# Another order of the units of groups 0 to 3 on three engines of a mixture-of-experts kernel

### What is the reference?

```python
h = (x - mu) * rsqrt(var + 1e-05) * ln_g + ln_b               # over the 128 values
h_norm = (h - h.mean(1)) * rsqrt(h.var(1) + 1e-08)            # over the 32 tokens of a sample
hyp = relu(subj_emb[ids] @ hyp_w1 + hyp_b1) @ hyp_w2 + hyp_b2
sty = relu(hyp @ sty_w1 + sty_b1) @ sty_w2 + sty_b2           # gamma, beta = halves of sty
h = h_norm * (softplus(gamma) + 1e-08)[:, None, :] + beta[:, None, :]
probs = softmax(h.reshape(-1, 128) @ router_w)                # 4096 tokens, 8 experts
gates, idx = top_k(probs, 2);  gates = gates / gates.sum(-1)
hid = relu(einsum('nd,edf->nef', h, exp_w1) + exp_b1)         # 512 wide
eout = einsum('nef,efd->ned', hid, exp_w2) + exp_b2
out = x + sum over the two chosen experts of gate * eout
```

### What does the change do?

The orders of units on TensorE, ScalarE and VectorE are lists in text. The change rewrites the beginning of the three lists; the order of everything behind it, and GpSimd's list, stay. No unit is added, removed or altered. In the new lists a unit of group 0 stands ahead of units of later groups where its inputs allow, and so in turn for groups 1, 2 and 3.

```diff
-PE_ORDER = """
-hp0 hp1 hp2 hp3 tr0 hp4 tr1 lg0 bk0 tr2 bk1 ps0 tr3 lg1 ps1 bk2 lg2 ps2 bk3 lg3 tr4 ps3 tu0 tu1 fa0 tu2 fb0 fa1 tu3 lg4 fb1 sp0
+PE_ORDER = """hp0 hp1 hp2 hp3 tr0 hp4 tr1 lg0 bk0 tr2 ps0 lg1 bk1 ps1 tr3 lg2 bk2 ps2 lg3 bk3 ps3 tr4 tu0 tu1 fa0 tu2 fb0 fa1 tu3 lg4 fb1 sp0
...
-ACT_ORDER = """
-hs1 sd0 hs2 sd1 za0 hs3 tb0 za1 so0 sq0 tb1 sd2 sd3 sd4 sx0 sq1 sx1 za2 za3 rw0 rw1 sq2 sx2 sq3 rw2 sx3 rw3 za4 sq4 sx4 ev0 sd5
+ACT_ORDER = """hs1 sd0 hs2 za0 sd1 hs3 tb0 so0 sq0 tb1 sd2 sx0 za1 za2 sq1 rw0 sx1 sd3 sq2 za3 rw1 sx2 sq3 rw2 sx3 sd4 rw3 za4 sq4 sx4 ev0 sd5
...
-DVE_ORDER = """
-oh0 hs0 st0 st1 rs0 st2 rs1 st3 ce0 st4 gm0 vt0 ce1 mx0 vt1 rs2 rs3 mx1 ch0 ce2 pl0 vt2 ce3 ch1 mx2 pl1 vt3 li0 ch2 mx3 pl2 wc0
-wc1 wc2 wc3 rs4 ch3 ce4 pl3 vt4 st5 mx4 wc4 rs5 li1 yb0 wc5 wc6 yb1 ch4 yb2 wc7 ce5 yb3 wc8 pl4 yb4 wc9 vt5 wc10 yb5 st6 yb6 wc11
+DVE_ORDER = """oh0 hs0 st0 rs0 st1 st2 rs1 ce0 gm0 vt0 mx0 rs2 ce1 ch0 vt1 pl0 mx1 st3 ce2 rs3 ch1 vt2 pl1 mx2 li0 st4 ce3 ch2 vt3 pl2 mx3 ch3
+rs4 wc0 pl3 wc1 wc2 wc3 ce4 vt4 st5 mx4 wc4 rs5 li1 yb0 wc5 wc6 yb1 ch4 yb2 wc7 ce5 yb3 wc8 pl4 yb4 wc9 vt5 wc10 yb5 st6 yb6 wc11
```

### What does the profiler show before the change?

The page is one execution under the profiler, slowest core; times in us unless marked ns, Lnnn a source line. Parts: engine busy times, 40 slices in busy tenths (PEclk is TensorE's granted clock), DMA queues, the critical chain, the costliest instruction groups (busy, mean ns, idle before and its releaser), DMA issues.

```text
span 257.6 us, 6256 instructions
## 1 busy us (share of the span) xinstructions
PE 184.4 (72%) x1380; PEld 170.8 (66%) x1380; DVE 144.3 (56%) x599; ACT 142.5 (55%) x472; POOL 137.4 (53%) x155
## 2 busy tenths in 40 slices
PE   2516754227997967979797797999999999992000
PEld 1314653226996866969796787999999999991000
DVE  4799897584286666865456723434333343310696
ACT  2856410323665576764568545756666576660581
POOL 4000377777707745764775777777776445363000
PEclk9999999999999999999999999999999999998555
DMA  4999411134124411112441123345421011000996
GB/s 116 266 370 305 124 56 48 53 86 114 51 46 111 115 43 32 55 51 64 103 116 42 53 81 105 96 126 130 127 82 38 23 33 33 28 27 15 329 396 240
DMA packets 25409, 27.87 MB, mean 108 GB/s; under 512 B 5713, under 2 KB 17043, under 8 KB 25374
## 3 DMA queue, kind: packets, MB, share of 16 engines
q1 hardware_dynamic: 20510, 18.82, 25.6%
q0 software_dynamic: 4320, 8.43, 9.7%
q10 hardware_dynamic: 544, 0.22, 0.3%
HBM read 15.94 MB, written 11.97 MB: 108 GB/s over the span
## 4 chain that ended last, share of the span: by engine, by line
PE 54%; issue 11%; DVE 9%; ACT 7%; DMA 7%; POOL 6%; SPq 4%; ACTq 2%; DVEq 1%; POOLq 0%
PE ps L826 26%; PE ps L807 23%; POOL rows L376 5%; ACT hid L483 4%; DVE X L717 3%; PE ps L795 2%; DMA X<-in_x_dram 2%; DMA W<-results 2%; ACT z L435 2%; DMA tile_in<-rows 1%; DVE X L720 1%; PE ps L766 1%; ACTq L467 1%; DMA rows<-H,place 1%; SPq L311 1%
## 5 line engine op out<-in xcount | busy, mean ns | idle before, releaser
L483 ACT ACTIVATE hid<-ps,B 128x128 f32<-128x128 f32 x284 | 89.3, 374 | 50.5 <-PE ps L807 48.7
L376 POOL DMA_INDIRECT rows<-H,place x64 | 63.9, 999 | 61.5 <-DVE place L639 43.5
L383 POOL DMA_INDIRECT results<-y,tile_in x71 | 70.7, 995 | 35.6 <-DVE y L706 21.3
L807 PE MATMUL ps<-xT,w_tile 128*128 128x128 f32 x568 | 86.4, 284 | 3.1 <-ACT hid L483 2.5
L826 PE MATMUL ps<-W,hid 128*128 x568 | 79.1, 283 | 10.3 <-ACT hid L483 7.4
L826 PEld LDWEIGHTS ps<-W,hid 128*128 128x128 f32 x568 | 69.8, 193 | 16.4 <-issue 16.2
L807 PEld LDWEIGHTS ps<-xT,w_tile 128*128 128x128 f32 x568 | 75.2, 196 | 5.6 <-ACT hid L483 3.0
L706 DVE TENSOR_TENSOR y<-ps,B 128x128 f32<-128x128 f32 x71 | 20.7, 291 | 55.7 <-PE ps L826 55.1
L697 DVE COPY w_tile<-W 128x512 f32 x71 | 31.6, 462 | 34.6 <-PE ps L807 27.9
L477 ACT ACTIVATE xT<-ps 128x128 f32<-128x128 f32 x71 | 20.2, 285 | 14.7 <-PE ps L795 11.0
L795 PE MATMUL ps<-ident,tile_in 128*128 128x128 f32 x71 | 19.8, 283 | 5.9 <-DMA tile_in<-rows 3.1
(11 more groups left out here) (124 smaller groups left out, 135.8 us busy)
## 6 DMA issues: line engine op xcount, KB each, us to landing
tile_in<-rows SPq DMA_DIRECT2D x71, 64.5 KB
W<-results SPq DMA_DIRECT2D x16, 256.0 KB, 5.4
X<-in_x_dram SPq DMA_DIRECT2D x8, 256.0 KB, 4.7
W<-in_L_cond_exp_w_dram SPq DMA_DIRECT2D x1, 2048.0 KB, 11.2
out_dram<-X SPq DMA_DIRECT2D x8, 256.0 KB, 4.4
results<-y,tile_in POOLq DMA_INDIRECT x71, 2.3
rows<-H,place POOLq DMA_INDIRECT x64, 2.4
rows<-filling SPq DMA_DIRECT2D x8, 64.5 KB
```

The costliest lines, as they stand in the source:

```text
L376: pool.indirect_dma_start(out=rows[:, :], out_offset=bass.IndirectOffsetOnAxis(ap=place[:, g, k, i:i + 1], axis=0), in_=H[:, k, g, i, :], ...
L383: pool.indirect_dma_start(out=results[:, :], out_offset=bass.IndirectOffsetOnAxis(ap=tile_in[:, i, D:D + 1].bitcast(i32), axis=0), in_=y[: ...
L483: last = act.activation(hid[:, i % 2, c, :], pHid(i, c), ACT.Relu, bias=B1[:, bass.ds(w // P + c, 1)])
L807: last = mm(pHid(i, c), w1_tile[:, i % 4, c * P:(c + 1) * P], xT[:, i % 2, :], start=True, stop=True)
```

### How fast was the old version?

| | before |
|---|---|
| time, median of 3 | 259.8 us (259.26 to 260.76) |
| the profiled execution: its time, its span | 259.34 us, 257.6 us |
| busy: TensorE, VectorE, ScalarE, GpSimd | 72%, 56%, 55%, 53% |
| busy us in 12.90:19.30, VectorE and TensorE | 6.02, 1.11 |
| busy us in 38.60:45.00, VectorE and TensorE | 5.14, 2.50 |
| busy us in 64.00:90.00 (26 us), VectorE and TensorE | 16.09, 24.23 |
| time waited by GpSimd's sends for a place table | 43.5 us |

### What was expected?

The prediction took a start, then TensorE, as the bound: group 0's 4.5 us are lost behind bias copy B, and the first product starts 1.0 us later. 259.8 + 1.0 gives 260.8 us, range 258.2 to 262.6.

### Faster or slower?

| | before | after |
|---|---|---|
| median of 20 executions | 260.53 us (257.72 to 263.20) | 263.12 us (261.14 to 265.75) |
| the profiled execution: its time, its span | 259.34 us, 257.6 us | 262.96 us, 261.2 us |
| place table of group 0 used by GpSimd | 29.24 us | 24.46 us |
| bias copy B on ScalarE | 55.46 us | 59.75 us |
| first product of the first tile | 59.47 us | 61.09 us |

A forecast was written before the change was run, and what follows sets the result against it.

The forecast's parts named there:

- The mechanism: Bias copy B on ScalarE, behind variance 4 on VectorE, holds the first transpose; group 0's 4.5 us are lost before TensorE.
- the lead of group 0: VectorE's group 0 chain moves forward: place 0 comes near 24.5 us, and loaded tiles come 4.5 us earlier.
- variance 4: On VectorE, moved only by its idle time, 5.9 us before and about 9.7 after; ends near 59.1 us.
- the size of the start: On TensorE, the first product starts near 60.5 instead of 59.47 us, 1.0 us later.
- the two register loads of VectorE: VectorE idle time in register loads in the new order, counted as 2.9 us.
- the wait for the square: VectorE idle time waiting for squares in the new order, counted as 0.2 to 0.3 us.
- other waits: VectorE idle: 3.9 us before group 0's logits, 0.7 at places 0 to 2, 1.95 at choose 3.
- The base of the sum: The kernel before, taken at 259.8 us with its first product at 59.47 us, to which 1.0 us was added.
- TensorE is 97% busy to 232 us, so the end follows that start: In the tiles from 59.23 us on, TensorE sets the pace, so a later start moves the end.
- The way to the other side: VectorE idle counted 3 us too high: first transposes near 56.7, kernel about 257.5 us; faster by over 0.5% had 0.14.

### Why was the prediction wrong in size?

The prediction said 1.0 us slower (260.8 us, range 258.2 to 262.6). Measured were 263.12 us against 260.53, 2.6 us in the medians, and 3.5 us by the ratio of 1.0135.

**The mechanism was right.** It said that the lead of group 0 would be lost, because the first transposed tile also waits for ScalarE's bias copy, which stands behind variance 4 of VectorE. The lead was there: GpSimd's first send went at 24.46 instead of 29.24 us. But the bias copy ran at 59.75 instead of 55.46 us and TensorE stood still for 6.06 us before it. With the first tile's work on ScalarE moved ahead of group 4's square, and nothing else, the changed kernel fell from a ratio of 1.0135 to 1.0067, and from 2.6 to 0.9 us above the kernel before in the medians. The late copy of B is the main cause of the outcome.

**The step that failed is the size of the start.** The only term of the sum, "the first product starts near 60.5 instead of 59.47: 1.0 us later", became 61.09, which is 1.6 us later, and about 2 us over several executions, as the next paragraph shows. Variance 4 ended 4.3 us later and not 3.8: the two register loads of VectorE took 3.19 us (1.81 and 1.38) and not 2.9, the wait for the square was 0.70 instead of the 0.2 to 0.3 counted, and other waits came out a little smaller than counted.

**The base of the sum was one execution, and a late one.** The old order makes VectorE wait for loads of x whose arrival varies: 1.20 us for the fourth load in the profile of before, 0.49 us in two other executions of the old order. In one of those the first product came at 58.33 us, not 59.47; 0.6 of these 1.1 us come from the loads of x, the rest from the second tile's load, which landed that much sooner. In the changed kernel neither wait is left, and in three executions the first product came at 61.09, 61.12 and 61.18 us. The late start so costs more than the profile of before shows: with four idle matmuls in each of four gaps of TensorE, which kept the clock up in both kernels, the spans still differed by 1.95 us in the medians (259.75 and 257.8 us). Besides, the 259.8 us that the sum began with were a median of three; over twenty executions it is 260.53, and these 0.7 us are no part of the mechanism.

**The clock was put at nothing.** The step "TensorE is 97% busy to 232 us, so the end follows that start" misread the trace: from 59.23 to 232.00 us TensorE is busy for 158.55 of 172.77 us, 92%, and between 80 and 160 us it has gaps of over 1 us. In the profile after, the granted clock fell from 2.4 to 1.2 GHz for 3.41 us at 117.9 us, behind 3 us in which TensorE was busy for 1.63, and the lateness of the tiles grew from 1.46 to 3.05 us. This is nearly half of the difference of the two profiled executions. How much of the difference over all executions it is, is not shown. On one chip, the sixteen idle matmuls shortened the span of the changed kernel from 261.75 to 259.75 us and that of the kernel before only from 257.9 to 257.8, which would give the falls 1.9 us of the loss. But the kernel before meets falls nearly as often: the mean granted clock was 0.9539 over the first twenty executions of the changed kernel and 0.9544 over 19 of the kernel before. With the spans this makes 24.1 and 23.6 us at the lower level, most of them behind the last tile, and since work at half the clock takes twice as long, I estimate that the difference costs 0.3 us; on the chip of the idle matmuls (0.9532 and 0.9552, 24.6 and 23.1 us) 0.7 us. The estimate is rough by 0.4 us, as the low stretch behind the last tile itself was 20.4 us in the profile after and 21.2 us in that of before. A start that is about 2 us late and 0.3 to 0.7 us of falls would add up to the 2.6 us of the medians. The Trainium skill, on the page "TensorE: Matmul & The Clock Gate", section "A second HAM failure mode: psum-queue depth-cycling", says that frequent short idle times between groups of matmuls can be enough to make the clock swing. These traces agree in part: each fall came behind a gap of 1.05 to 1.30 us, but gaps of 1.17 and 1.15 us in the profiled execution of the kernel before brought none.

**The way to the other side** (too much idle time counted, 257.5 us) did not come: more was idle, not less. The time that VectorE lost sat mainly in the tail of the new order, where choose 3 waits for its logits. With the four weight copies put back between mix 3 and choose 3, variance 4 ended at 56.99 instead of 59.58 us.

What stays open: why the clock falls at a given gap in one execution and not in another, and whether the new order meets more falls at all. The kernel before had the same gaps, with 1.64 and 1.27 us of 3 busy, and kept its clock in the profiled execution. No run moved the gaps in time and left all else alone. The 0.9 us left with the first tile's work moved ahead also stay open; they would fit a profile of before that starts later than most executions of its kernel, but only two undisturbed starts of the old order were profiled.

### What carries over to other kernels?

Before the first stage of a chain is sped up, list all that its consumer waits for: here a loaded tile and a small bias copy both stood ahead of the first transposes, and the copy had been put at the end of another engine's list. On an engine with a fixed order a unit moved forward costs the idle time that its neighbours used to fill: a consumer set right behind its producer on another engine (choose 3 behind mix 3) leaves the whole trip to TensorE, 2.03 us here, uncovered. Take a start that the sum rests on from several executions: one profile of the old order put the first product at 59.47 us, another at 58.33. And where TensorE has thin stretches, read the granted clock of several executions of both kernels, not of one, before a difference of 1% is given to the clock or to an order of work: here the one profiled fall was nearly half of the difference of the two profiles, and the mean clocks over all executions hardly differ.

### What did the runs show of the hardware that was not expected?

- The falls of the granted clock in the tiles all lasted 3.41 us at 1.2 GHz and cost 1.4 to 1.8 us each: one in the profile after (117.9 us), one with the first tile's work moved ahead on ScalarE (93.4 us), two with the four weight copies put back ahead of choose 3 (93.2 and 117.1 us), two in the second profile of the changed kernel (96.1 and 120.0 us). In the 3 us ahead of them TensorE was busy for 1.26 to 1.64 us; at the same places of the profile of before it was busy for 1.27 and 1.64 us of 3, and no fall came.
- The clock's rise at the start of the tiles varies between executions of the same kernel: in three profiled executions of the new order, whose first products came within 0.1 us, TensorE did 19, 13 and 12 matmuls from 70 to 72 us, and the second tile came 1.31, 1.99 and 2.35 us later than in the profile of before. This rise is read from the durations (eight matmuls took 1.91 us ahead of it and 1.06 behind it); the clock of the profile's rows stands at 1.00 on both sides.
- Extra work on TensorE cost nothing where it filled its gaps: the kernel before ran at 259.52 us with four idle matmuls in each of four gaps and at 259.61 us without.
- The loads of x at the start arrive with a spread between executions (0.49 and 1.20 us of waiting for the same load in three profiled executions of the old order), and an order that waits for them carries this on: the bias copy's transpose started at 55.69 us in one of them and at 55.08 us in another.
